# Causal attention: value products of a quad in two groups instead of three, and a later output copy

## The diff under test

The pieces run in two groups: piece 0 (512 columns) at c = 2 in place of c = 1, and pieces 1, 2 and 3 together at c = 0, where 2 and 3 ran; nothing runs at c = 1. In the same way the last quads are finished with `[1, 2, 3]`. ScalarE's `out(n - 2)` comes behind the two exponentials of head 0 in place of ahead of them.

```diff
-        PIECES = [[2, 3], [0], [1], []]
+        PIECES = [[1, 2, 3], [], [0], []]
...
                     run(pe, first, second, last)
-                    values(NQ - 2, 0, [2, 3])
+                    values(NQ - 2, 0, [1, 2, 3])
                     values(NQ - 1, 1, [0, 1, 2, 3])
...
                         u = (hh // QH) % 2
-                        if c == 0 and n >= 2:
-                            out(n - 2)
                         act.wait_ge(sc2.sem, sc2.at(m, 1))
                         act.activation(PT[u][c][:, 0:1024], B[:, 0:1024], ACT.Exp).then_inc(ex.sem, 1)
                         act.wait_ge(sc2.sem, sc2.at(m, 2))
                         act.activation(PT[u][c][:, 1024:1280], B[:, 1024:1280], ACT.Exp).then_inc(ex.sem, 1)
+                        if c == 0 and n >= 2:
+                            out(n - 2)
```

## The program it belongs to

```python
qkv = x @ w_attn + b_attn                      # 128 -> 3 * 128
attn = einsum('bhqd,bhkd->bhqk', q, k) / sqrt(8)
attn = where(tril, attn, -inf)
out = einsum('bhqk,bhkd->bhqd', softmax(attn), v)   # 512 positions, 16 heads, 16 batches
```

## Baseline

| | |
|---|---|
| median of three runs | 2657.89 us (2655.51 to 2657.89) |
| profiled execution, its own time | 2657.67 us |
| its span in the profile | 2655.9 us |
| value products, first and last start | 1730.5 and 2274.7 us |
| busy in the stretch 1740 to 2270 us (530 us) | TensorE 513.45, VectorE 435.88, ScalarE 354.59, GpSimd 203.74 us |
| copies of a quad (`o_quad`) in that stretch | 61, mean 597 ns |
| granted TensorE clock in that stretch | 1.00 |

### Its profile

How to read it: one execution, slowest core, us unless ns; L and a number is a source line. 1 busy time by engine, 2 the same in 40 slices (tenths; PEclk the granted TensorE clock), 3 DMA queues, 4 the chain that set the end, 5 groups by cost and what they waited for, 6 DMA issues and landing times. The chain is left out here.

```text
span 2655.9 us, 61092 instructions
## 1 busy us (share of the span) xinstructions
PE 2410.1 (91%) x21356; PEld 1506.3 (57%) x21440; DVE 2113.5 (80%) x5975; ACT 1779.0 (67%) x4218; POOL 1454.5 (55%) x1491
## 2 busy tenths in 40 slices
PE   5699999999898999999989946799999999699997
PEld 2377777776565777777756623355555554345443
DVE  7788888887777888888867766788888886388887
ACT  7777878877445787787764455266666666466664
POOL 6777777775225777777742264133333333265554
PEclk8899999999999999999999966699999999799998
DMA  4111111111011111111110013322222221000000
GB/s 123 24 32 34 33 32 34 32 33 33 14 33 30 34 34 30 34 33 31 38 23 17 12 54 107 102 62 68 74 72 70 69 68 38 1 13 13 13 13 17
DMA packets 81088, 108.04 MB, mean 41 GB/s; under 512 B 31957, under 2 KB 57361, under 8 KB 76049
## 3 DMA queue, kind: packets, MB, share of 16 engines
q1 hardware_dynamic: 79744, 103.61, 15.3%
q10 hardware_dynamic: 1040, 0.52, 0.1%
HBM read 48.27 MB, written 16.78 MB: 24 GB/s over the span
## 5 line engine op out<-in xcount | busy, mean ns | idle before, releaser
L1455 DVE TENSOR_REDUCE maxima<-scores_a 128x1 f32<-128x512 f32 (+3 forms) x1024 | 429.9, 482 | 71.5 <-PE scores_a L1353 71.2
L538 POOL TENSOR_TENSOR rnorm<-sumsq,mhalf 128x16 f32<-128x16 f32 x128 | 372.9, 2913 | 133.0 <-DVE sumsq L781 132.8
L1335 POOL TENSOR_SCALAR_AFFINE_SELECT probs_t<-probs_t 128x384 f32<-128x384 f32 (+1 forms) x512 | 196.8, 409 | 366.5 <-ACT probs_t L1437 366.5
L1435 ACT ACTIVATE probs_t<-scores_b 128x1024 f32<-128x1024 f32 x256 | 262.3, 1025 | 163.0 <-PE scores_b L1401 163.0
L550 POOL TENSOR_TENSOR rot_a<-rot_a,rot_b 128x512 f32<-128x512 f32 x128 | 211.1, 1649 | 148.3 <-DVE rot_b L755 148.3
L1351 PE MATMUL scores_a<-k_stack,q_stack 96*128 96x512 bf16 (+3 forms) x1024 | 239.7, 310 | 8.1 <-PEq L1053 6.4
L546 POOL TENSOR_TENSOR rot_a<-rot_a,rot_b 128x512 f32<-128x512 f32 x128 | 216.8, 1693 | 0.0
L1353 PE MATMUL scores_a<-mk 128*128 128x128 bf16 x1024 | 194.5, 225 | 0.0
L677 PEld LDWEIGHTS o_ps<-v,probs_t 128*64 128x64 f32 x2048 | 128.9, 137 | 93.3 <-issue 92.8
L1401 PE MATMUL scores_b<-q_stack,k_stack 128*128 128x384 bf16 (+3 forms) x940 | 164.5, 294 | 16.7 <-issue 9.7
L1366 PE MATMUL o_t_quad<-probs_t,values_quad 128*32 128x512 f32 (+3 forms) x2048 | 177.2, 441 | 2.6 <-POOL probs_t L1335 2.6
(11 more groups left out here) (210 smaller groups left out, 6856.8 us busy)
## 6 DMA issues: line engine op xcount, KB each, us to landing
vx<-v SPq DMA_DIRECT2D x256, 130.0 KB, 2.4
q_stack<-qk_split SPq DMA_DIRECT2D x96, 192.0 KB
k_stack<-qk_split SPq DMA_DIRECT2D x96, 192.0 KB
qk_split<-qk_parts SPq DMA_DIRECT2D x16, 768.0 KB, 3.7
out_dram<-out SPq DMA_DIRECT2D x16, 256.0 KB, 2.3
s_shifted<-S SPq DMA_DIRECT2D x32, 127.0 KB
wq<-in_L_ffn_wqkv SPq DMA_DIRECT2D x2, 768.0 KB, 5.5
q_stack<-neg_max_parts SPq DMA_DIRECT2D x96, 8.0 KB, 1.8
```

What stands on the lines that cost most here:

```text
L538: pool.tensor_tensor(rn[:, :], ss[:, :], mhalf[:, :], ALU.pow).then_inc(q["rn"].sem, 1)
L1335: pool.affine_select(diag, diag, [[0, n_], [1, P]], ALU.is_ge, 0.0, base=0, channel_multiplier=-1).then_inc(cut.sem, 1)
L1435: act.activation(PT[u][c][:, 0:1024], B[:, 0:1024], ACT.Exp).then_inc(ex.sem, 1)
L1455: last = dve.tensor_reduce(MX[g][:, hh % GH, i:i + 1], A[:, OFF[i]:OFF[i] + (i + 1) * P], AX, ALU.max)
```

## On the chip

Slower: a run takes 0.65% more time than it did.

| | before | changed |
|---|---|---|
| median, us | 2657.89 (2655.51 to 2659.66, 6 runs) | 2674.7 (2673.63 to 2676.97, 6 runs) |
| ratio to before | | 1.0065, 95% interval 1.0052 to 1.0078 |
| span of the profiled execution, us | 2655.9 | 2672.7 |
| last start of a value product, us | 2274.7 | 2291.8 |

The change makes the kernel 16.8 us slower, and the causal stage holds all of it: the last value product starts 17.1 us later.

The account below looks back on a forecast made before the run. The prediction took TensorE, in program order at about 8.7 us per quad, to bound the causal stage. Its terms summed to +0.1 to +0.34 us per quad over 64 quads, likeliest 12 us: 2669 us, range 2653 to 2681.

Parts of the forecast that it names:

- The two costs and the saving: Causal stage, per quad: TensorE 0.4 us behind head 0's exponential, VectorE 0.1 to 0.2 us more waiting; merging saves 0.25 us.
- the loop: Head 1, without value products: scores_b and exponential can't go round in under 1.72 us; TensorE alone would need about 1.33.
- The merge: Value products on TensorE: two groups in place of three save some 0.25 us per quad, 16 us over 64 quads.
- The sum: Whole causal stage: +0.1 to +0.34 us per quad over 64 quads, 6 to 21 us slower, likeliest 12.
- VectorE's share: Scores_a of heads 1 and 2: maxima and splitting make TensorE wait an estimated 0.1 to 0.2 us more per quad.
- the likeliest 12 us: Causal stage: the likeliest slowdown within 6 to 21 us over 64 quads, giving 2669 us.
- the two terms as stated: Per quad: exponential wait less merge saving, net +0.1 to +0.15 us; TensorE's waiting for VectorE, 0.1 to 0.2 us.
- VectorE as the second limit: Heads 1 and 2: four maxima take 1.69 us, scores_a come 1.72 apart, splitting adds some 1 us every second quad.
- The copy: Copy of o_quad behind head 0's exponentials: nothing won; its 0.6 us before head 1's exponential hide under the 512-column group.
- The way to the other side: Head 1: scores and exponentials have slack, it costs only 1.33 us, 16 us come off: 2642 us; faster by over 0.2%: 0.13.

## Looking back

### Why the prediction was right

The forecast was slower, 2669 us in a range of 2653 to 2681 us; it came out slower by 16.8 us, 2674.7 against 2657.89 us. The two costs and the saving that it named are the ones that the runs show. The reason that it gave for the output copy is not.

**The main cause: a head without value products is held by other engines, not by TensorE.** TensorE runs in program order, and each head's scores_b waits for the first exponential of the head before. From scores_b to the next scores_b this loop takes 1.72 us (0.65 to the exponential's start, 1.02 for it, the rest for the signal). With the value products of head 1 gone, TensorE has less work there than that, so it waits for the rest of the loop: scores_b at 2008.30, the exponential until 2009.97, the next scores_b at 2010.02, while the last scores_a matmul between them had started at 2009.59. With half of head 0's first exponential cut out, the time from head 0's first exponential to head 1's fell from 1.77 us (1.72 in half of the quads, 1.82 in those where ScalarE also negates maxima) to 1.38 us, TensorE's own work. With the cut of that exponential and shorter maxima at head 1, the changed kernel took 2644.44 us in place of 2674.7: 30.3 us, or 0.49 per quad in the traces, are the price of the empty head, about 0.39 by the exponential loop and about 0.10 by VectorE.

**The merge saves what was said, nearly.** The prediction took 0.25 us per quad, 16 us in all, from the overhead of a group. With that exponential and those maxima cut, two groups took 2644.44 us and three, with the same cuts, 2657.94: 13.5 us, 0.21 per quad. Some 0.04 per quad of waiting for maxima was left in the first of them, so the merge alone comes to 0.25. The merged group held TensorE 1.43 us for 768 columns, against 0.79 for 384. The Trainium skill, "TensorEngine Tiling (Array Packing)", Key Properties, says that a change of the tiling mode drains TensorE, and each value group is such a change, from 128 to 32 columns of the array and back. By that rule a group costs time beyond its columns, and the 0.21 to 0.25 us per quad agree; whether the drain is all of it no run here separates.

**The sum.** Per quad, the loop cost 0.39 us and the merge gave back 0.25: net 0.14, where the prediction had 0.1 to 0.15. VectorE's share was put at 0.1 to 0.2 and is 0.14: the intervals from head 1 to 2 and 2 to 3 together are 4.30 us in the changed kernel, 4.20 with both cuts, and 4.16 without the wait that is left there. Together that is 0.28 us, as measured (8.89 less 8.61), and 61 quads of it are 17 us. So each term was within its bounds, and the likeliest 12 us were low for another reason: the two terms as stated add up to 0.2 to 0.35 us per quad, 13 to 22 us, but the sum was written down as 0.1 to 0.34, 6 to 21 us, with a likeliest value below the middle of its own terms.

**VectorE as the second limit** was argued from the four maxima (1.69 us) and the splitting, and held more firmly than the sum shows. With the exponential cut alone the kernel did not gain but took 2679.33 us: TensorE was 0.39 us earlier at head 1 and 0.36 us later again at head 2, waiting for maxima. The two limits lie one behind the other, and taking either away alone brings little: shorter maxima alone gave 2670.23 us, 4.5 less, which the intervals of the totals don't separate from the changed kernel, though the trace has the same 0.07 us per quad.

**The copy.** The prediction said that nothing is won by moving the output copy behind head 0's exponentials and that its 0.6 us, in front of head 1's exponential, hide under the 512-column group that follows. Within the whole change the outcome holds: with the two groups alone and the copy in its old place the kernel took 2672.61 us, not clearly different. The place where it hides is another: the copy (2010.13 to 2010.73) runs beside scores_b of head 1 (from 2010.02), and the exponential starts 0.65 us behind scores_b (2010.67), as at the other heads. Only where the negated maxima follow it does that exponential come 0.10 us late, and VectorE's limit swallows that. What the prediction didn't see is why the move is harmless. With the copy moved alone, in the old order of pieces, the kernel took 2730.07 us, 72.9 more than the kernel before beside it (2657.16 us), because the next quad's piece 0 then waits at head 1 for the PSUM tile that the copy empties. The other half of the change, piece 0 at head 2, is what makes room for the later copy.

**The way to the other side**, that head 1 costs only TensorE's own work and the kernel falls to 2642 us, needed slack in the loop. There is none: the loop takes its 1.72 us. A time near it came only with half of the exponential and part of the maxima cut out (2644.44 us), so the price of that case was about right and its condition wasn't met.

### What to carry to other kernels

Filling work between dependent steps of an in-order engine should be spread so that each gap gets as much as the loop through the other engines takes (here 1.72 us, with 1.38 of TensorE's own); merging groups saves their overhead only if no gap falls below that. Before a saving on one engine is counted, find the second limit as well: here the exponential and the maxima each hid behind the other. When a reader of a single-buffered tile is moved later, look up which instruction writes the tile next, and where that stands in its engine's order.

### What the runs showed of the hardware

- VectorE's last splitting step (bf16 from two inputs in SBUF, 32x128) took 280 ns as the median in the changed kernel and 565 ns with the shortened exponential alone. With the shortened exponential, 29 of 30 such steps started 0.09 us after a cut of GpSimd had started, and these are the 29 that took some 565 ns. In the changed kernel 29 of 30 started 0.26 us ahead of a cut, and with the two groups alone 29 of 30 started some 0.19 us ahead of one: these took 280 ns. The Trainium skill, "SBUF — State Buffer", Who interferes with whom, says that a VectorE instruction with two SBUF inputs contends with a GpSimd instruction that reads SBUF; the steps that started after the cut agree with it, those that started ahead of it weren't slowed. The 0.28 us that the step lost are the 0.27 us by which head 2 to 3 grew in just these quads, so this is where that run lost time against the changed kernel (2679.33 against 2674.7 us); that the overlap is the cause was not separately tested.
- Four f32 matmuls with 32 weight columns each, in four column groups of the array, ran side by side: their eight records of 512 columns, 0.60 us each on the mean, lie within 1.06 us. Overlap at the ends alone doesn't give that: a bf16 matmul of 512 columns is recorded with 0.38 us and the next starts 0.21 us later, so 0.17 us overlap, and by an estimate from this eight in a row would take 8 times 0.43, some 3.4 us.
- The releaser that the profile names can be the wrong one of two: with the copy moved alone it put 80.0 us of waiting of TensorE's weight loads and 64.7 us of its matmuls, largely the same time, down to GpSimd, whose cut had ended 2.03 us before TensorE went on (2004.63 less 2002.60). The copy that it really waited for ended 0.15 us before (2004.48).
